# A macaron transformer layer on one core: shared products ahead of the gathers, shared additions moved to GpSimd, and a new order on VectorE

### What is the reference?

```python
logits = x @ router_w.T                       # 64 experts
topk_w, topk_ids = top_k(softmax(logits), 8)  # 8 experts of each token, weights normalised
# each expert takes its first C = 64 tokens in token order
g = einsum("ecd,edf->ecf", xb, w_gate);  u = einsum("ecd,edf->ecf", xb, w_up)   # F = 96
y = einsum("ecf,efd->ecd", silu(g) * u, w_down)
routed = segment_sum(y[...] * weight, tok)    # back to the tokens
gu = x @ ws_gate_up;  sg, su = gu[:, :96], gu[:, 96:]
shared = silu(sg) * su @ ws_down              # every token
return routed + shared
```

### What was edited?

In each expert block GpSimd forms the first shared product before the weights of the last group, and all eight products before the first gather (six before, and the last two between gathers). It also does five of the eight shared additions; VectorE keeps the last three, which count on a semaphore of their own. Eight gathers are issued ahead of the first scatter where there were ten: six, then a wait for the second unit's gate and up products, then two. On VectorE the second half of the list is started at once, its merging and opening come a unit earlier, `match` of the unit two ahead stands in front of `sum_copy`, and a third `same` buffer lets it. On TensorE the transposes of the list's places (`places(0)`) come two up products later, and those of the second half a unit earlier.

```diff
--- before.py
+++ after.py
@@ -172,7 +172,7 @@
         hid = [carve(2 * F) for _ in range(2)]
         hT = [carve(2 * P) for _ in range(2)]
         y_r = [carve(2 * D) for _ in range(2)]
-        same = [carve(3 * P) for _ in range(2)]
+        same = [carve(3 * P) for _ in range(3)]
         shh = [carve(GT * P) for _ in range(2)]
         shu = [carve(GT * P) for _ in range(2)]
 
@@ -242,7 +242,7 @@
                       top8_found=NT, top8_marked=NT, keys_ready=NG, exp_ready=NG, masked_exp=NG, exp_sum=NG, exp_sum2=NG,
                       exp_recip=NG, weights_ready=NG, keys_transposed=1, list_step=73,
                       slots_transposed=2, indices_ready=2, shared_up_in_psum=NG, shared_up_copied=NG, shared_silu=NG, shared_hidden=NG,
-                      shared_out_in_psum=NG, shared_out_copied=NG, shared_added=NG, neg_mean=NG, slotsT_in_psum=NP2 // 2, slotsT_copied=NP2 // 2,
+                      shared_out_in_psum=NG, shared_out_copied=NG, shared_added=NG - 3, shared_added_last=3, neg_mean=NG, slotsT_in_psum=NP2 // 2, slotsT_copied=NP2 // 2,
                       gate_up_in_psum=NQ, silu_ready=NQ, hidden_ready=NQ, hiddenT_in_psum=NQ, hiddenT_copied=NQ, y_in_psum=NQ,
                       weights_masked=NQ, weights_picked=NQ,
                       y_weighted=2 * NQ, pairs_matched=2 * NQ, repeats_found=2 * NQ, rows_step=2 * NQ, rows_ready=NQ, sums_in_psum=NQ,
@@ -286,6 +286,7 @@
                 self.shp, self.shs, self.shh = n("shared_up_in_psum"), n("shared_silu"), n("shared_hidden")
                 self.shc = n("shared_up_copied")
                 self.sho, self.shy, self.shx = n("shared_out_in_psum"), n("shared_out_copied"), n("shared_added")
+                self.shl = n("shared_added_last")
                 self.gat = [n(f"gathered{i}") for i in range(NGB)]
                 self.gtp, self.gts = n("slotsT_in_psum"), n("slotsT_copied")
                 self.gu, self.sil, self.hid = n("gate_up_in_psum"), n("silu_ready"), n("hidden_ready")
@@ -401,7 +402,7 @@
                     store_w(NG - 1, 1)
 
                 def store_base(g, r):
-                    wait(sp, f.shx, g + 1)
+                    wait(sp, f.shx if g < NG - 3 else f.shl, g + 1 if g < NG - 3 else g - (NG - 3) + 1)
                     sp.dma_start(acc_dram[f.p][T:2 * T, :].rearrange("(i p) d -> p i d", p=P)[:, bass.ds(g * GT, GT), :],
                                  x_sb[:, bass.ds(g * GT, GT), :]).then_inc(f.base[r].sem, 16)
                 def store_list(h):
@@ -576,22 +577,26 @@
                     wait(pool, f.es, g + 1)
                     wait(pool, f.rden, g + 1)
                     pool.tensor_tensor(w, w, den_r[r].unsqueeze(2).to_broadcast([P, GT, E]), ALU.mult).then_inc(f.w.sem, 1)
+                def shared_mul(g, r):
+                    wait(pool, f.shs, g + 1)
+                    wait(pool, f.shc, g + 1)
+                    wait(pool, f.sho, g - 1)
+                    pool.tensor_tensor(shh[r][0:F, :], shs[r][0:F, :], shu[r][0:F, :], ALU.mult).then_inc(f.shh.sem, 1)
+
+                def shared_add(g):
+                    wait(pool, f.shy, g + 1)
+                    xs = x_sb[:, g * GT:(g + 1) * GT, :]
+                    pool.tensor_tensor(xs, xs, z_sb[:, g * GT * P:(g + 1) * GT * P].rearrange("p (i d) -> p i d", i=GT),
+                                       ALU.add).then_inc(f.shx.sem, 1)
                 pool.wait_ge(s_cst, 4)
                 for g in range(4):
                     inverse_std(g)
                 for g in range(NG):
                     if g + 4 < NG:
                         inverse_std(g + 4)
+                    if g == NG - 1:
+                        shared_mul(0, 0)
                     weights(g, g % 2)
-
-
-
-
-                def shared_mul(g, r):
-                    wait(pool, f.shs, g + 1)
-                    wait(pool, f.shc, g + 1)
-                    wait(pool, f.sho, g - 1)
-                    pool.tensor_tensor(shh[r][0:F, :], shs[r][0:F, :], shu[r][0:F, :], ALU.mult).then_inc(f.shh.sem, 1)
 
                 def gather(k):
                     wait(pool, f.gtp, (k - NGB) // 2 + 1 if k >= NGB else 0)
@@ -600,17 +605,19 @@
                     pool.indirect_dma_start(out=gat[k % NGB], out_offset=None, in_=xw_dram[f.p],
                                             in_offset=bass.IndirectOffsetOnAxis(ap=gidx[:, k:k + 1], axis=0),
                                             ).then_inc(f.gat[k % NGB].sem, 16)
-                for g in range(NG - 2):
+                shared_mul(1, 1)
+                for g in range(2, NG - 1):
                     shared_mul(g, g % 2)
+                    shared_add(g - 2)
+                shared_mul(NG - 1, 1)
                 for r in range(2):
                     wait(pool, f.xns[r], 16 * (NG // 2))
                     wait(pool, f.ws[r], 16 * (NG // 2))
-                gather(0)
-                shared_mul(NG - 2, 0)
-                gather(1)
-                shared_mul(NG - 1, 1)
-                ahead = lambda q: min(NP2, 10 + 2 * q)
-                for k in range(2, ahead(0)):
+                ahead = lambda q: min(NP2, 8 + 2 * q)
+                for k in range(6):
+                    gather(k)
+                wait(pool, f.gu, 2)
+                for k in range(6, ahead(0)):
                     gather(k)
                 for r in range(2):
                     wait(pool, f.base[r], 16 * (NG // 2))
@@ -854,7 +861,7 @@
                     wait(dve, f.shy, g + 1)
                     xs = x_sb[:, g * GT:(g + 1) * GT, :]
                     dve.tensor_tensor(xs, xs, z_sb[:, g * GT * P:(g + 1) * GT * P].rearrange("p (i d) -> p i d", i=GT),
-                                      ALU.add).then_inc(f.shx.sem, 1)
+                                      ALU.add).then_inc(f.shl.sem, 1)
 
                 dve.wait_ge(s_blk, 2)
                 wait(dve, f.ktp, 1)
@@ -869,17 +876,17 @@
 
                 def match(q):
 
-                    r = q % 2
+                    r, s3 = q % 2, q % 3
                     cols = list_row[:, q * 2 * P:(q + 1) * 2 * P]
                     wait(dve, f.lrow[q // 2], 16)
-                    wait(dve, f.sm, q - 1)
-                    dve.scalar_tensor_tensor(out=same[r][:, 0:P], in0=cols[:, 0:P], scalar=kc[:, 2 * q:2 * q + 1],
+                    wait(dve, f.sm, q - 2)
+                    dve.scalar_tensor_tensor(out=same[s3][:, 0:P], in0=cols[:, 0:P], scalar=kc[:, 2 * q:2 * q + 1],
                                              in1=first_of[:, 0:P], op0=ALU.is_equal, op1=ALU.mult).then_inc(f.eq.sem, 1)
-                    dve.scalar_tensor_tensor(out=same[r][:, P:3 * P], in0=cols, scalar=kc[:, 2 * q + 1:2 * q + 2],
+                    dve.scalar_tensor_tensor(out=same[s3][:, P:3 * P], in0=cols, scalar=kc[:, 2 * q + 1:2 * q + 2],
                                              in1=first_of[:, P:3 * P], op0=ALU.is_equal, op1=ALU.mult).then_inc(f.eq.sem, 1)
                     wait(dve, f.eq, 2 * q + 2)
-                    dve.tensor_reduce(count[r][:, 0:1], same[r][:, 0:P], X, ALU.add).then_inc(f.dup.sem, 1)
-                    dve.tensor_reduce(count[r][:, 1:2], same[r][:, P:3 * P], X, ALU.add).then_inc(f.dup.sem, 1)
+                    dve.tensor_reduce(count[r][:, 0:1], same[s3][:, 0:P], X, ALU.add).then_inc(f.dup.sem, 1)
+                    dve.tensor_reduce(count[r][:, 1:2], same[s3][:, P:3 * P], X, ALU.add).then_inc(f.dup.sem, 1)
                     wait(dve, f.dup, 2 * q + 2)
                     wait(dve, f.row, q - 1)
                     row, spared = row_f[r][:, 0:2], row_f[r][:, 2:4]
@@ -919,31 +926,30 @@
                     dve.tensor_copy(sum_r[r], bank[6][:, 0:2 * D]).then_inc(f.smc.sem, 1)
 
                 dve.wait_ge(s_msk, 3)
-                for g in range(5):
+                top_blocks(1)
+                for g in range(NG - 3, NG):
                     shared_add(g)
-                top_blocks(1)
-                for g in range(5, NG):
-                    shared_add(g)
+                match(0)
                 hidden(0)
-                match(0)
                 pick(0)
                 match(1)
+                hidden(1)
                 pick(1)
+                merge_blocks(1)
                 for q in range(NQ):
-                    if q + 1 < NQ:
+                    if q and q + 1 < NQ:
                         hidden(q + 1)
-                    sum_copy(q)
-                    if q == 0:
-                        merge_blocks(1)
-                    if q == 1:
-                        open_blocks(1)
-                    if q == 2:
-                        top_tokens(1)
-                    if q == 3:
-                        indices(1)
                     if q + 2 < NQ:
                         match(q + 2)
+                    sum_copy(q)
+                    if q + 2 < NQ:
                         pick(q + 2)
+                    if q == 0:
+                        open_blocks(1)
+                    if q == 1:
+                        top_tokens(1)
```

(6 more changed lines are left out.)

### What did one profiled run look like?

How to read it: one execution, slowest core, us unless ns; L and a number is a source line. 1 busy time by engine, 2 the same in 40 slices (tenths; PEclk the granted TensorE clock), 3 DMA queues, 4 the chain that set the end, 5 groups by cost and what they waited for, 6 DMA issues and landing times.

```text
span 889.1 us, 17025 instructions
## 1 busy us (share of the span) xinstructions
PE 675.8 (76%) x5060; PEld 310.2 (35%) x5121; DVE 606.8 (68%) x1572; ACT 461.0 (52%) x1060; POOL 389.1 (44%) x509
## 2 busy tenths in 40 slices
PE   4886567503799999999999999999970388577650
PEld 3644444402133333333333333332220264354430
DVE  4877644344978888888888888888813569754430
ACT  5742222201177777777777777777773675222310
POOL 5546787676431331331331331330004655677762
PEclk9996778655599999999999999999995559657865
DMA  6996443243424444444444444434110131544324
GB/s 185 254 232 188 78 72 62 37 103 63 89 56 99 91 84 100 86 82 100 84 83 100 85 82 101 85 81 102 26 36 18 37 89 52 146 79 66 62 33 107
DMA packets 233724, 80.26 MB, mean 90 GB/s; under 512 B 166888, under 2 KB 226440, under 8 KB 233608
## 3 DMA queue, kind: packets, MB, share of 16 engines
q1 hardware_dynamic: 212936, 64.94, 33.0%
q0 software_dynamic: 12288, 10.49, 8.1%
q10 hardware_dynamic: 8448, 4.20, 1.6%
HBM read 49.94 MB, written 31.49 MB: 92 GB/s over the span
## 4 chain that ended last, share of the span: by engine, by line
PE 49%; issue 11%; DVE 9%; POOL 8%; DMA 7%; ACT 7%; another core or an unknown queue 1%; POOLq 0%; ACTq 0%; SPq 0%; DVEq 0%
PE psum L1453 14%; PE psum L1444 12%; PE psum L1431 10%; DMA sums<-sums_sb,sidx 6%; ACT arena L1203 5%; POOL sums L623 4%; PE psum L1263 1%; PE psum L1407 1%; PE psum L1265 1%; POOL arena L600 1%; PE psum L1272 1%; PE psum L1393 1%; PE psum L1249 1%; PE psum L1421 1%
## 5 line engine op out<-in xcount | busy, mean ns | idle before, releaser
L984 DVE TENSOR_REDUCE arena<-psum 128x2 f32<-128x1024 f32 x256 | 308.8, 1220 | 53.1 <-PE psum L1431 50.2
L1203 ACT ACTIVATE arena<-psum 128x512 f32<-128x512 f32 x512 | 282.1, 600 | 116.1 <-PE psum L1444 105.7
L1431 PE MATMUL psum<-arena 126*128 126x512 bf16 x512 | 198.8, 395 | 8.9 <-DVE arena L984 4.5
L1444 PE MATMUL psum<-arena 128*128 128x512 bf16 x451 | 173.2, 387 | 7.1 <-ACT arena L1203 3.4
L1453 PE MATMUL psum<-arena 128*32 128x512 f32 x1024 | 136.2, 604 | 1.3 <-ACT arena L1194 1.3
L679 POOL CAST arena<-arena 128x256 bf16<-128x256 f32 x32 | 12.7, 396 | 264.9 <-issue 260.9
L623 POOL DMA_INDIRECT sums<-sums_sb,sidx x64 | 102.9, 1607 | 58.5 <-DVE sums_sb L919 33.1
L1444 PEld LDWEIGHTS psum<-arena 128*128 128x128 bf16 x512 | 50.7, 100 | 150.1 <-ACT arena L1203 122.3
L919 DVE COPY sums_sb<-psum 128x256 f32<-128x256 f32 x32 | 13.6, 425 | 95.5 <-DMA sums<-sums_sb,sidx 55.7
L600 POOL DMA_INDIRECT arena<-dispatch_rows,arena x64 | 64.8, 1013 | 20.7 <-issue 18.3
L1431 PEld LDWEIGHTS psum<-arena 126*128 126x128 bf16 x512 | 49.6, 99 | 37.8 <-DVE arena L984 15.0
(11 more groups left out here) (138 smaller groups left out, 1095.8 us busy)
## 6 DMA issues: line engine op xcount, KB each, us to landing
arena<-qk_parts SPq DMA_DIRECT2D x128, 96.0 KB
ctx<-arena SPq DMA_DIRECT2D x32, 256.0 KB, 2.0
qk_parts<-arena SPq DMA_DIRECT2D x32, 192.0 KB, 3.8
dispatch_rows<-xn_sb ACTq DMA_DIRECT2D x16, 256.0 KB, 2.3
arena<-lists SPq DMA_DIRECT2D x16, 256.0 KB
sums<-x_sb SPq DMA_DIRECT2D x16, 256.0 KB
arena<-qk_parts SPq DMA_DIRECT2D x64, 64.0 KB
arena<-ctx SPq DMA_DIRECT2D x64, 64.0 KB, 2.4
```

What stands on the lines that cost most here:

```text
L984: dve.tensor_reduce(mx_r[r % 2][:, 2 * p:2 * p + 2], src, X, ALU.max).then_inc(a_mx, 1)
L1203: act.activation(p_r[tau % NPB], bank[4 + tau % 2][:, :], ACT.Exp, scale=SCALE).then_inc(a_P, 1)
L1431: ins = pe.matmul(bank[tau % 4][:, :], heads(q_st[r], rows, g)[:, qt * P:(qt + 1) * P], heads(k_st[r], rows, g), start=True, stop=True)
L1444: pe.matmul(bank[4 + tau % 2][:, :], keys, heads(q_st[r], rows, g), start=True, stop=True)\
```

### What were the times without the change?

| | us |
|---|---|
| median of three runs (lowest to highest) | 890.02 (889.10 to 890.67) |
| time of the profiled execution | 890.89 |
| its span in the trace | 889.1 |
| busy: TensorE / VectorE / ScalarE / GpSimd | 675.8 / 606.8 / 461.0 / 389.1 |
| first scatter to last scatter issued, first expert block | 87.67 to 190.48 |
| the same, second expert block | 774.02 to 878.20 |

### What was expected?

Each expert block was bound by the path from token list to first scatter, then sixteen turns GpSimd issues back to back. Per block 3.0 + 2.8 - 0.4 = 5.4 us, for two 10.8, kept as 9: 881 us, range 875 to 888.

### What happened to the run time?

Run time stayed within half a per cent, down by 0.4%.

| | before | after |
|---|---|---|
| median of 17 runs (lowest to highest), us | 890.67 (886.71 to 892.42) | 887.14 (884.81 to 889.95) |
| ratio after to before, 95% interval | | 0.996 (0.9946 to 0.9974) |
| profiled execution, its span, us | 890.89, 889.1 | 886.09, 884.3 |

What follows compares the result with a forecast made beforehand.

Steps and rivals of the forecast that it cites:

- two gathers fewer: Ahead of the first scatter: put another pair into a turn of the late, landing-bound part, about 0.4 us back per block.
- the turns: First scatter turns: GpSimd's waits for VectorE's list work before second and fourth pairs, 2.8 us over, mostly go.
- the start: Each expert block, token list to first scatter: first scatter near 771 instead of 774.02, 3.0 us saved.
- The step that failed: Start: six gathers of 1.25 us follow the indices, ready at about 751.8, end near 761; silu near 764.
- The additions on GpSimd: Start: VectorE loses five additions, 4.19 us, from its queue and is also free by about 764.
- The second unit's silu: Start: held up by the gather burst, waiting 4.03 us; should start near 764 instead of 769.9.
- the burst of gathers: Start: ten gathers taken to hold up the second unit's silu, which waited 4.03 us.
- the merge and the match ahead of the first copy of sums: Start: list merge, match and pick, 5.0 us, ahead of that copy; copy near 770, first scatter near 771.
- The way to the other side: Five GpSimd additions stretch the shared chain, gathers start some 6 us later, merge delays first scatter: about 894 us; slower 0.07.

### Why was the prediction right in direction and wrong in size?

**The main cause of the gain is VectorE's new order in the units.** The kernel gained 3.5 us (887.14 against 890.67). From the first to the last scatter the two expert blocks became 2.4 and 3.6 us shorter, 5.9 us together. With VectorE's order put back as it was (and TensorE's transposes of the second half of the list with it), these stretches were 3.0 us longer each again, and the time was 889.77 us, not told apart from the 890.32 us of the kernel before in the same comparison. With ten gathers ahead as before the change, but the new order, they stayed at 100.5 and 101.6 us, so two gathers fewer are not the cause.

**Right in its cause, partly by luck in its size: the turns.** The prediction read two waits for VectorE, 1.38 and 1.98 us in front of the second and fourth scatter pair, took most of their excess as gain, and gave 0.4 us back for two gathers fewer ahead: 2.4 us per block. Measured were 2.4 and 3.6; the two waits fell to 0.31 and 0.30 us in the second block. But a wait of 1.26 us now stood in front of the third pair, and only 1.9 us of the gain had come by the fourth pair in each block. The other 0.5 and 1.7 us came in later turns, where the forecast had a loss of 0.4.

**Wrong: the start, 3.0 us saved in each block.** From the list's first step to the first scatter the first block saved 1.05 us and the second lost 2.77. The step that failed said that, with the products out of the way, six gathers follow the indices at the time when these were ready before, so that the second unit's silu starts near 764 us, 27.9 us after the list's start (736.15), where it was 33.8. In the second block it came 33.6 us after it, in the first 33.8, where it was 37.9. Three things were missing.

- *The additions on GpSimd hold VectorE's list up.* The prediction counted them as 4.2 us taken from VectorE's queue. But in the second block the list then took 20.8 us instead of 15.5, and its smallest steps waited for GpSimd: four steps that took 0.43 us together took 2.68. With the five additions left out altogether the list took 18.0 us, the starts were 1.2 and 2.0 us shorter, and the kernel took 884.21 us, 2.9 less. Put back on VectorE they gave 888.53 us with starts within 0.3 us of the changed kernel: the move was even there. Of the 2.5 us that stayed in the list without the additions, 1.84 were a wait for TensorE's transposes of the list's places, which the change puts behind two more up products; with these and the last two shared products back in their old places the list took 15.5 us.
- *The gathers could not have followed a short list either.* All eight products now stood in front of the first gather, and the last one was done 20.0 us after the list's start, while the forecast left the first gather at 16.6. In the changed kernel the list was later still, and the first gather came at 21.9. The place of the products did not show in the time: with the additions out and the last two products between the gathers again the first gather came at 16.6 us, and the kernel took 884.62 us, no less than without the additions alone. TensorE finishes the shared products before it takes up the gathered rows; in the second block it did so 24.8 us after the list's start there and 24.9 with all eight products in front.
- *The second unit's silu was hung on the wrong path.* The forecast put it 3 us behind the last of six gathers. In the changed kernel it came 4.0 us behind (761.40 to 765.42), but by the trace it stood behind the first unit: the rows of the second gather landed at 759.7, and from TensorE's transposes at 759.75 the first gate and up products, the first silu, the first `hidden` and the second gate and up products took the 5.7 us up to it.

**Right, with a limit: the burst of gathers.** The prediction took the 4.03 us wait of the second unit's silu as an effect of ten gathers in a row. After the change that silu waited 1.09 us. With ten gathers in one burst put back the kernel took 896.63 us, 9.5 more, and a silu waited 6.9 and 4.4 us, though it was the first unit's. That this burst costs time is shown, and with it the change would have been a loss against the 890.32 us of the kernel before in the same comparison. That it takes ten gathers is not: with six, and the five additions behind them, the first unit's silu of the second block waited 3.38 us. The trace's semaphore events show that these silus waited for TensorE: the count that their gate and up products raise came 2.9 us after the recorded end of the products with the ten gathers put back (771.46 and 768.61), and 3.9 us after it before the change (769.90 and 766.00). What held TensorE up stays open.

**Right: the merge and the match ahead of the first copy of sums.** They were counted as 5.0 us in front of it, which put the first scatter 7.0 us behind the second unit's silu (764 to 771). It came 7.0 and 7.1 us behind it, where it was 4.0 and 4.1 before. So the start missed by the silu alone: relative to the list it came 4.1 us earlier in the first block and 0.2 in the second, and 3.0 us more stood behind it in both. Taking the new order away again shortened the starts by only 1.2 and 1.0 us, since two matches and picks then stood ahead of the second `hidden`, and the copy waited for TensorE.

**The way to the other side that the prediction named**, five additions that stretch the shared chain on GpSimd, did not happen there: the products kept their pace, and the last one ended 20.0 us after the list's start, where it was 22.0 before. The additions cost time on VectorE instead, and by that way the first gather did come later, 21.9 us after the list's start in the second block instead of 16.6. The Trainium skill, page "SBUF — State Buffer", section "Who interferes with whom", has the rule: a VectorE instruction with two SBUF inputs contends with a GpSimd instruction that reads SBUF, and so do copies and tensor_scalar in their two-port modes, and the one that comes second is blocked until the first is through. The traces agree: steps of those kinds stretched three- to sevenfold, MAX8 with its one input kept its 0.29 us. Where five additions stood back to back, one such step was held through all five, 6.76 us, and not through one alone.

The trace's sum closes: 0.6 less up to the list, 1.05 less and 2.8 more in the starts, 2.4 and 3.6 less in the turns, 0.2 less between the blocks and 0.3 more at the end give the 4.8 us between the two profiled spans, of which the medians show 3.5.

### What carries over to other kernels?

Work moved from VectorE to GpSimd is priced at both ends: the time it takes on GpSimd, and what VectorE runs at that moment, since here tiny copies, scalar steps and two-input steps waited for long GpSimd operations (a list of 15.5 us became 20.8), and five back-to-back additions let none through. A transfer that is moved ahead gains only up to the next thing that its consumer also needs; look for that in the timeline before the gain is booked. Where an issuing engine is the limit, look first for the queue in front of it that does short list work between its results: undoing that reordering made the turns 3.0 us longer here, and the time was no longer told apart from that before the change.

### What was not expected of the hardware?

- VectorE got no turn between five GpSimd additions queued back to back: one operation on 128x2 elements took 6.76 us instead of 0.16, and ended with the fifth addition; in the first block one on 128x8 elements took 6.35 us. That kernel, with the additions behind the sixth gather, took 897.31 us.
- With ten gathers issued in one burst a ScalarE silu waited 6.9 and 4.4 us although its multiplies had ended by the records; the semaphore count that they raise came only as the wait ended. With six, a wait and two, the first two units' silus waited at most 1.8 us, but later ScalarE copies waited up to 3.1 us in the same way, and with six gathers and the five additions behind them a silu waited 3.38 us. The cause stays open.
